# Moving the bulk loads of a fused attention and expert kernel from SyncE and GpSimd to ScalarE

### Which function is being tuned?

```python
x = x + mlstm(layernorm(x), ctx, ctx)   # 4 heads of 32; q from x, k = v = ctx
x = x + ffn(layernorm(x))

# mlstm: igate, fgate = [q, k, v] @ kernels + biases
cums  = cumsum(log_sigmoid(fg))
log_D = cums[s] - cums[t] + ig[t]       # for t <= s
m     = max_t(log_D);  D = exp(log_D - m)
C     = (q @ k.T / sqrt(32)) * D
h     = C / (max(|sum_t C|, exp(-m)) + 1e-6) @ v   # then a norm over each head

# ffn: xn = layernorm(x) * gamma + beta
abel  = gelu(xn @ abel_w + abel_b)
moe   = top-2 of 8 experts: gelu(xn @ ew1 + eb1) @ ew2 + eb2
moe   = moe @ expm(g0) @ expm(g1) @ expm(g2)
gate  = sigmoid([abel, moe] @ gc_w + gc_b)
ffn   = x + abel * (1 - gate) + moe * gate
```

### What was edited?

The list of SyncE keeps the loads needed first; `el` and `er` of batch 1 move ahead of the generators (`gmat`) and of the context of batch 2. The expert weights `w1f` and `w2s`, the parameters `prm`, the second batch's `vbd`, and (from GpSimd) its `el` and `er` are issued by ScalarE: two of them behind the first log sigmoid, four behind the first two copies of the matrix powers. No computation is changed.

```diff
@@ SyncE
-            x4 = x.rearrange("p (t c) d -> p t c d", c=C)
-            load_tiles(xs, x4, 0, s_x)
+            load_tiles(xs, x_tiles, 0, s_x)
             sp.dma_start(fst[:, :], first).then_inc(s_first, 16)
             load_tiles(cT, ctx_t, 0, s_c)
-            load_tiles(xs, x4, 1, s_x)
+            load_tiles(xs, x_tiles, 1, s_x)
+            sp.dma_start(el[0][:, :, :], el_in[:, 0:NB[0]]).then_inc(s_fixed[0], 16)
+            sp.dma_start(er[0][:, :, :, :], er_in[:, :, 0:NB[0]]).then_inc(s_fixed[0], 16)
             sp.dma_start(gmat[:, :, :, :], gens).then_inc(s_gens, 16)
             load_tiles(cT, ctx_t, 1, s_c)
-            sp.dma_start(el[0][:, :, :], el_in[:, 0:NB[0]]).then_inc(s_fixed[0], 16)
-            sp.dma_start(er[0][:, :, :, :], er_in[:, :, 0:NB[0]]).then_inc(s_fixed[0], 16)
             load_tiles(vbd, ctx_v, 0, s_v)
-            sp.dma_start(w1f[:, :, :], w1).then_inc(s_w1, 16)
-            sp.dma_start(prm[:, :], params).then_inc(s_params, 16)
             decay_rows(0)
-            load_tiles(vbd, ctx_v, 1, s_v)
-            sp.dma_start(w2s[:, :, :], w2).then_inc(s_w2, 16)
             decay_rows(1)
@@ GpSimd
             scan_rows()
-            g.dma_start(el[1][:, :, :], el_in[:, NB[0]:N]).then_inc(s_fixed[1], 16)
-            g.dma_start(er[1][:, :, :, :], er_in[:, :, NB[0]:N]).then_inc(s_fixed[1], 16)
             query_rstd(1)
@@ ScalarE
+            def expert_loads():
+                act.dma_start(w1f[:, :, :], w1).then_inc(s_w1, 16)
+                act.dma_start(prm[:, :], params).then_inc(s_params, 16)
+
+            def later_loads():
+                t0, t1 = BATCHES[1]
+                act.dma_start(el[1][:, :, :], el_in[:, NB[0]:N]).then_inc(s_fixed[1], 16)
+                act.dma_start(er[1][:, :, :, :], er_in[:, :, NB[0]:N]).then_inc(s_fixed[1], 16)
+                act.dma_start(vbd[:, t0:t1], ctx_v[:, t0:t1]).then_inc(s_v[1], 16)
+                act.dma_start(w2s[:, :, :], w2).then_inc(s_w2, 16)
+
             log_sigmoid(0)
+            expert_loads()
             exp_power(0)
             exp_transposed(0)
+            later_loads()
             transposed(1)
```

More of the change, by code:

```diff
@@ L366, in normalizer_cols @@
             return bank[:, 0:NH * NB[i]]
+        x_tiles = x.rearrange("p (t c) d -> p t c d", c=C)
         block = stack.enter_context(nc.Block())
```

### What did one profiled run look like?

One profiled execution on the slowest core, in us unless ns is written; L12 is line 12 of the kernel. 1 busy time (PEld: TensorE's weight loads), 2 busy tenths in 40 slices (PEclk: granted clock), 3 DMA queues, 4 the chain that ended last, 5 costly groups with the idle time before them and its releaser, 6 DMA issues.

```text
span 116.1 us, 2498 instructions; the slowest of 8 cores (114.0 to 116.1 us)
## 1 busy us (share of the span) xinstructions
PE 103.8 (89%) x825; PEld 95.5 (82%) x825; DVE 75.1 (65%) x288; ACT 58.4 (50%) x147; POOL 48.1 (41%) x87
## 2 busy tenths in 40 slices
PE   6859995199998999999999999999999999999850
PEld 6749594189596999799999969999899999999740
DVE  5655996014998697577368977368987657524562
ACT  4073347033353888854975623636644846636220
POOL 7538970008057305749401959500767802330000
PEclk9985599755599999999999999999999999999996
DMA  2999999940000000000000000000010000100011
GB/s 75 167 303 225 261 228 234 358 175 3 0 9 0 0 6 3 0 0 8 0 0 0 8 0 0 0 0 0 6 45 0 0 6 6 45 0 0 6 45 45
DMA packets 2887, 6.58 MB, mean 57 GB/s; under 512 B 432, under 2 KB 1710, under 8 KB 2618
## 3 DMA queue, kind: packets, MB, share of 16 engines
q1 hardware_dynamic: 2682, 5.77, 18.2%
q0 software_dynamic: 192, 0.65, 2.2%
HBM read 5.86 MB, written 0.52 MB: 55 GB/s over the span
## 4 chain that ended last, share of the span: by engine, by line
PE 65%; DVE 13%; DMA 9%; issue 4%; POOL 3%; ACT 1%; SPq 1%; DVEq 0%; POOLq 0%
PE pb L1330 23%; DMA er<-least 7%; PE pb L1320 7%; PE pb L1321 6%; PE pb L1322 6%; PE pa L1193 4%; PE pa L1235 2%; DMA xs<-in_x 2%; PE pa L1179 2%; POOL rstd L422 2%; PE pa L1167 2%; PE pa L1352 2%; PE pa L1300 2%; PE pb L1167 1%; PE pa L1350 1%
## 5 line engine op out<-in xcount | busy, mean ns | idle before, releaser
L635 ACT ACTIVATE hT<-pb,prm 128x256 f32<-128x256 f32 x64 | 26.8, 469 | 16.1 <-PE pb L1322 15.9
L1330 PE MATMUL pb<-w2s,hT 128*128 128x128 f32 x256 | 33.8, 275 | 0.0
L1330 PEld LDWEIGHTS pb<-w2s,hT 128*128 128x128 f32 x256 | 31.1, 192 | 0.2 <-ACT hT L635 0.2
L986 DVE SCALAR_TENSOR_TENSOR acc<-pb,wr,acc 128x128 f32<-128x128 f32 x56 | 17.2, 343 | 15.7 <-PE pb L1330 15.6
L1320 PE MATMUL pb<-xnh,w1l 128*128 128x256 f32 x64 | 20.7, 324 | 0.0
L1322 PE MATMUL pb<-xnh,w1h 128*128 128x256 f32 x64 | 18.1, 282 | 0.0
L1321 PE MATMUL pb<-xnl,w1h 128*128 128x256 f32 x64 | 18.0, 282 | 0.0
L1320 PEld LDWEIGHTS pb<-xnh,w1l 128*128 128x128 f32 x64 | 12.2, 190 | 1.1 <-issue 0.8
L1321 PEld LDWEIGHTS pb<-xnl,w1h 128*128 128x128 f32 x64 | 12.1, 190 | 0.0
L1322 PEld LDWEIGHTS pb<-xnh,w1h 128*128 128x128 f32 x64 | 12.1, 188 | 0.0
L477 POOL TENSOR_TENSOR w1l<-w1f,w1h 128x512 fp32r<-128x512 f32 x4 | 5.4, 1379 | 14.0 <-ACT w1h L595 14.0
(11 more groups left out here) (187 smaller groups left out, 211.0 us busy)
## 6 DMA issues: line engine op xcount, KB each, us to landing
w1f<-in_w SPq DMA_DIRECT2D x1, 1024.0 KB, 15.2
w2s<-in_w SPq DMA_DIRECT2D x1, 1024.0 KB, 11.2
vbd<-in_ctx_v SPq DMA_DIRECT2D x1, 792.0 KB, 9.2
out<-res SPq DMA_DIRECT2D x4, 128.0 KB, 1.8
er<-in_er_in POOLq DMA_DIRECT2D x1, 420.0 KB, 15.7
xs<-in_x SPq DMA_DIRECT2D x1, 384.0 KB, 5.0
gmat<-in_gens SPq DMA_DIRECT2D x1, 384.0 KB, 6.2
cT<-in_ctx_t SPq DMA_DIRECT2D x1, 384.0 KB, 7.3
```

Of the source, the lines that this page charges most:

```text
L635: a.activation(hT[:, e % 2, f, :], pb[:, f, 0:T], ACT.Gelu, bias=b1[:, HF * e + f:HF * e + f + 1]).then_inc(s_h, 1)
L986: ins = v.scalar_tensor_tensor(out=acc[:, par, c, :], in0=product, scalar=weight, in1=acc[:, par, c, :], op0=ALU.mult, op1=ALU.add)
L1330: ins = m.matmul(pb[:, 2 + e % 2, D * c:D * c + D], hT[:, e % 2, f, P * c:P * c + P], w2s[:, HF * e + f, :], start=(f == 0), stop=(f == HF ...
```

### How long did it take before?

| what | value |
|---|---|
| time before, median of 3 runs | 118.02 us (117.92 to 118.3) |
| the profiled execution | 118.0 us, span 116.1 us on the slowest core |
| PE, ACT, DVE, POOL busy | 89%, 50%, 65%, 41% of the span |
| share of the chain that is `DMA er<-least` | 7% |
| `w1f` load, 1024 KB, issued by SyncE | 15.2 us from issue to landing |
| `prm` load, 287 KB, issued by SyncE | 16.2 us |
| `er` load of batch 2, 420 KB, issued by GpSimd | 15.7 us |
| SyncE's time to issue `w1f`; the strided `er` of batch 1 | 0.42 us, from 5.64 us on; 0.98 us |
| `w2s` load, 1024 KB, issued by SyncE | 11.2 us |

### What was expected?

The prediction took the kernel to be bound by the small decay-row transfer, then by TensorE's own work before the exponents. 118.0 less 2.4 (earlier exponents) less 0.8 (clock) gave 114.8 us, range 113.4 to 116.6.

### Did it help?

The edit cost 1.9% of the run time.

The changed kernel took 120.42 us (median of 4 runs, 119.98 to 120.61) against 118.16 us (4 runs): a ratio of 1.0186, 95% interval 1.0148 to 1.0223. It is slower by 1.9%. A ratio uses only the fast executions of a kernel, at most 1.5% above its fastest and with both dies alike; in the two experiments that move the four later loads most executions were slower, with single cores several us longer at a lower granted clock, and why stays open.

What follows compares the result with a forecast made beforehand.

Steps and rivals of the forecast that it cites:

- small row transfers freed from a long queue: Before the exponents: decay rows no longer stand behind 1024 KB of expert weights; exponents start near 20.4 us, 2.4 us saved.
- TensorE's clock kept up behind a shorter gap: At the four exponent products: with less idle time the clock, 0.50 before, may hold; counted as 0.8 us.
- a queue of their own lets the decay rows land in 2 to 4 us: On SyncE's queue: only small, older loads stay ahead of the decay rows, expected at about 17 to 18.5 us.
- The sum: Whole kernel: 118.0 us less 2.4 for the earlier exponents and 0.8 for the clock gives 114.8 us.
- The reading of the kernel before: Decay rows landed 8.38 us after their issue ended, behind 1024 KB of expert weights on one queue; TensorE idle 3.67 us.
- The generators were mis-sized: Early loads: generators move behind 210 KB of el and er, up to 0.9 us, partly paid back; 0.4 us taken.
- ScalarE's issues: Before the transposed queries: four loads, about 2.4 us of issue, overrun 1.66 us idle, making the queries about 0.85 us late.
- The way to slower that was named: ScalarE's six issues block while its queue drains; transposed queries 5 us late, time about 119 us; slower given 0.07.

### Why was the prediction wrong?

The prediction was 114.8 us, by two gains: small row transfers freed from a long queue, so that the exponents start near 20.4 us instead of 22.86, and TensorE's clock kept up behind a shorter gap. The kernel took 120.42 us, and on its slowest core the exponents started at 24.75 us.

- **The step that failed: a queue of their own lets the decay rows land in 2 to 4 us.** They took 8.08 us, against 8.38 us before (both from the start of the last issue, not from its end, as the prediction has it), and TensorE waited 3.63 us for them against 3.67. The sum put the bulk on ScalarE's queue at nothing for the rows. But from 15.4 to 19.0 us that queue kept the 16 DMA engines 100% busy, and none of the 44 packets of the rows moved, though the first row transfer had been issued by 15.3 us; then they passed among 525 packets of the bulk. With four of ScalarE's loads (2.4 MB) issued behind the first decay and nothing else changed, the rows landed in 3.80 us and the exponents started at 20.68 us. (2 to 4 us from 14.43 us is also 16.4 to 18.4 us, not the 17 to 18.5 us written; the sum does not use it.) The reading of the kernel before, rows behind the bulk in one queue, is not refuted: there `prm` landed at 22.3 us and the rows, behind it in the queue, at 22.81. What does not follow is that another queue is free.
- **The generators were mis-sized.** Moving them behind two small loads was priced at 0.4 us, by the bytes of those loads. TensorE got to them 1.97 us later, most of which is SyncE's time: it issues in order, and the two loads ahead took 0.50 and 0.98 us to issue, so the generators went out at 4.13 us instead of 2.57. TensorE's fixed order puts the gate transposes behind the first generator products, so the log sigmoid, the rows' issue and, in the changed kernel, the bulk loads all came later.
- **Main cause of the measured outcome.** The generators' delay of 2 us passed to the end, because the bulk is now issued right behind the log sigmoid: it stands just ahead of the rows whenever these come. The rows were issued 2.0 us later (medians over the cores, 15.76 against 13.76) and the exponents started 2.5 us later (24.38 against 21.91); the other 0.5 us is a longer landing. With the bulk on ScalarE but the old load order, the rows were issued 1.85 us earlier than in the changed kernel and the exponents started 1.85 us earlier; that kernel took 1.0096 of the time before, against 1.0186. With the load order changed alone, and the bulk still issued from 5.67 us on, the rows were issued 2.1 us later than before and the exponents started at the same time (21.88); the ratio was 0.9936.
- **The clock gave nothing**, since the gap it depended on did not shrink: the four exponent products took 2.07 us, as before. That the gap matters is borne out in part: with the load order changed alone the waits shrank (2.41 us at most, against 2.56 to 6.65 before) and the products took 1.13 to 2.07 us over the cores, against 2.07 or 2.08 on every core before; with the old order and the four later loads behind the first decay they took 1.11 us on four cores, but still 2.06 us on one without a wait. There the clock fell to 0.50 later on, from 23 to 26 us on the slowest core, so how much of the 0.8 us counted for it would have lasted is not shown.
- **ScalarE's issues were priced about right and were not what set the time.** The transposed queries came 2.29 us later (16.98 against 14.69); less the 1.97 us by which the generators were late, that is 0.32 us where 0.85 was counted; TensorE then waited 3.63 us anyway. The way to slower that was named, ScalarE blocked for 5 us, is not what happened: its six issues took 3.5 us in all.
- **With both faults taken away** (old load order, four later loads behind the first decay) four of ten executions took 114.74 to 116.22 us, close to what was predicted for the change; the other six took 117.79 to 119.67, no better than before. The expected gain exists in some executions, and that kernel does not hold it.

The 1.0% that moving the bulk alone loses is found at the rows too: on the slowest cores the exponents started 0.93 us later and the traced execution took 0.91 us longer. What stays open is what a turn at the DMA engines is. The Trainium skill ("DMA: Bandwidth & Descriptors", section "Queues, rings and completion order") says that each engine takes turns between queues by packets of several descriptors. The traces do not show turns of that size at first: from 15.4 to 19 us of the changed kernel 266 packets of ScalarE's queue passed and none of the rows'. In the run with the four later loads issued behind the first decay, the rows' first packet moved within 0.4 us of the landing of the first expert weights (1024 KB) on every core, as if the turn were the whole load. From 19 us on the packets of both queues did pass side by side.

### What carries over to other kernels?

A small transfer that the next step waits for is not freed by giving the bulk another queue; what helped here was to keep bulk off the DMA engines in the microseconds around it, by issuing 2.4 MB so late that they start behind it. Issuing bulk so early that it is through was not tried. Before tying loads to a point in the computation, look at what that point waits for: loads with a fixed early start absorbed a delay of 2 us that the tied loads passed on in full. In an in-order list of issues, count the issue time of each entry as well as its bytes.

### What did the runs show of the hardware?

- In the changed kernel, row transfers of 2 to 4 KB on a queue with no other work moved no packet for 3.6 us, while another queue kept all 16 DMA engines busy; the last of the three landed 8.08 us behind the start of its issue. With 2.4 MB of the other queue issued later it landed in 3.80 us.
- In that second run the engines were 88.2% busy while the rows stood still, and on all eight cores the rows' first packet moved within 0.4 us of the landing of the 1024 KB load on the other queue.
- A strided load of 140 KB cost SyncE 0.98 us to issue, against 0.43 us for a plain one of 384 KB in the kernel before; a strided 420 KB load cost ScalarE 0.95 us in the changed kernel and 1.74 us in the run with the old load order.
- The same expert weights (1024 KB) landed 6.0 us behind their issue from ScalarE, where most earlier loads were done, against 15.2 us when they were issued early among all the others; issued 7.4 us later (13.07 against 5.64), they were there earlier, at 19.1 us against 20.8.
